# Attention and table-lookup FFN block: the opening work spread over DVE, POOL, ACT and one adding DMA

## The diff under test

DVE normalises the first two tiles of each half of x and POOL the other two. The second low part of the first x half is made before the reciprocal steps of the second half, where it stood behind them. The idle transposes are 28 before the x transposes and 9 behind them, where both were 22. DVE's clearing of four blocks of `p_t` moves to the start, and the first `alibi` behind the low part of the first keys. The casts of the indices go from DVE to ACT, and the lookups of the first head one step back. Eight additions of the output bias on POOL become one DMA, issued from POOL, that adds it to all of `acc`.

```diff
-WARM_UP = 22
+WARM_UP = 28, 9
+SHARED = 2
...
-            sp.dma_start(term[:, 0:HID], b_out.partition_broadcast(P)).then_inc(small_landed, 16)
...
-                pe.wait_ge(xn_ready, 4 * c + 4)
+                pe.wait_ge(xn_ready, (4 - SHARED) * (c + 1))
+                pe.wait_ge(xn_pooled, SHARED * (c + 1))
...
-            keep_warm()
+            keep_warm(WARM_UP[0])
             turn_x(0)
-            keep_warm()
+            keep_warm(WARM_UP[1])
...
-            xn_hi_of(0, (0,))
+            xn_hi_of(0)
             root(1)
-            xn_hi_of(0, (1,))
...
                         exp(n, p, i)
+                        if kind == FIRST and p == 0 and i % 2 == 0:
+                            piece = slice(i // 2 * LUT_PIECE, (i // 2 + 1) * LUT_PIECE)
+                            act.wait_ge(idx_landed, 16)
+                            act.activation(codes[:, piece], w_ffn[:, piece].bitcast(I32),
+                                           ACT.Copy).then_inc(codes_ready, 1)
...
                 if c == 1:
-                    xn_lo_of(0, (0,))
+                    xn_lo_of(0)
                 dve.wait_ge(root_done, c + 1)
...
             def normalise(c):
-                for t in range(4 * c, 4 * c + 4):
+                for t in range(4 * c, 4 * c + 4 - SHARED):
...
+            zero0, zero1 = pt_at(0, 3) + 2 * P, pt_at(1, 7) + 2 * P
+            for part in range(2):
+                dve.memset(p_t[part][:, zero0:zero0 + P].bitcast(F32), 0.0)
+                last = dve.memset(p_t[part][:, zero1:zero1 + P].bitcast(F32), 0.0)
+            last.then_inc(cleared, 1)
             statistics(0)
             normalise(0)
             statistics(1)
-            xn_lo_of(0, (1,))
             normalise(1)
...
-            dve.wait_ge(made, 4 + HEADS)
-            make_alibi(0, 0, 0)
...
             lo_of(0, 0, "k0", 1, 2)
+            dve.wait_ge(made, 4 + HEADS)
+            make_alibi(0, 0, 0)
             lo_of(0, 0, "q1", 0, 3)
...
-                    dve.wait_ge(idx_landed, 16)
-                    dve.tensor_copy(codes[:, piece], w_ffn[:, piece].bitcast(I32)).then_inc(codes_ready, 1)
                     dve.wait_ge(codes_ready, part + 1)
...
-                        if i % 2 == TERM_AT:
+                        if i % 2 == (1 if kind == FIRST and p == 0 else TERM_AT):
                             look_up(n, kind, p, i // 2)
...
+            def normalise(c):
+
+                pool.wait_ge(ln_step, LN_STEPS * (c + 1))
+                for t in range(4 * c + 4 - SHARED, 4 * c + 4):
+                    pool.tensor_scalar(xn[:, t, :], acc[:, t, :], moments[:, t, 0:1], ln[:, 1, t:t + 1],
+                                       ALU.subtract, ALU.mult).then_inc(xn_pooled, 1)
+
+            normalise(0)
             qk_lo(1, 0)
+            normalise(1)
+            pool.wait_ge(xn_ready, 2 * (4 - SHARED))
+            pool.wait_ge(xn_pooled, 2 * SHARED)
+            pool.dma_start(acc[:, :, :], b_out.partition_broadcast(P).unsqueeze(1).broadcast_to((P, NT, HID)), accum_op=ALU.add).then_inc(based, 16)
             qk_lo(2, 1)
             v_lo(1)
-            pool.wait_ge(xn_ready, NT)
-            pool.wait_ge(small_landed, 32)
...
-                        if kind == FIRST and p == 0:
-                            pool.tensor_tensor(acc[:, i, :], acc[:, i, :], term[:, 0:HID],
-                                               ALU.add).then_inc(based, 1)
-                        elif i % 2 == SUM_AT:
+                        if not (kind == FIRST and p == 0) and i % 2 == SUM_AT:
```

More of the change, by code:

```diff
@@ L213, in block_ffn @@
         v_landed, o_landed, stored = sem("v_landed"), sem("o_landed"), sem("stored")
+        xn_pooled = sem("xn_pooled")
         xn_turned, scores_done, p_turned = sem("xn_turned"), sem("scores_done"), sem("p_turned")
@@ L523, in turn_x, with keep_warm @@
                     last.then_inc(xn_turned, 1)
-            def keep_warm():
-                for _ in range(WARM_UP):
+            def keep_warm(times):
+                for _ in range(times):
                     pe.transpose(ps_t[:, 0, 0:P], ident[:, :], ident[:, :])
             pe.wait_ge(made, 3)
-            keep_warm()
+            keep_warm(WARM_UP[0])
             turn_x(0)
-            keep_warm()
+            keep_warm(WARM_UP[1])
             pe.wait_ge(xn_lo, 2)
@@ L854, in look_up @@
                 if kind == FIRST and p == 0:
-                    dve.wait_ge(idx_landed, 16)
-                    dve.tensor_copy(codes[:, piece], w_ffn[:, piece].bitcast(I32)).then_inc(codes_ready, 1)
                     dve.wait_ge(codes_ready, part + 1)
-                elif kind == FIRST and part == 0:
-                    dve.wait_ge(based, NT)
-                else:
+                elif not (kind == FIRST and part == 0):
                     dve.wait_ge(term_added, n * (2 * TERMS) + (p - 1) * TERMS + part)
@@ L864, in look_up @@
                 if kind == FIRST and p == 0:
-                    dve.wait_ge(small_landed, 32)
+                    dve.wait_ge(small_landed, 16)
                 dve.tensor_scalar(target, codes[:, piece], column(entry, n, p), column(table, n, p),
@@ L885, in add_out @@
                 dve.wait_ge(unit_used, no - 1)
-                dve.wait_ge(based, NT)
+                dve.wait_ge(based, 16)
                 rows = acc[:, 2 * c:2 * c + 2, :].rearrange("p t h -> p (t h)")
```

## The computation

```python
xn = _layernorm(x, axis=-1)
qkv = xn @ qkv_w + qkv_b
scores = jnp.einsum('bhid,bhjd->bhij', q, k) + _alibi_mask(s, NUM_HEADS)[None]
ctx = jnp.einsum('bhij,bhjd->bhid', jax.nn.softmax(scores, axis=-1), v)
attn = ctx @ out_w + out_b
h = jax.nn.silu(xn @ lut[gate_idx].T) * (xn @ lut[up_idx].T)
x = x + attn + h @ lut[down_idx].T
```

## Baseline

| what | value |
|---|---|
| time, median of 3 runs (lowest to highest) | 531.51 us (531.38 to 532.7) |
| the profiled execution | 532.76 us |
| its span in the profile | 530.9 us |
| TensorE (PE) busy | 515.0 us, 97% |
| DVE busy | 410.5 us, 77% |
| POOL busy | 340.6 us, 64% |
| ACT busy | 303.8 us, 57% |
| mean granted TensorE clock | 0.997 |
| DMA, mean | 25 GB/s |

### One profiled run, no edit

The page is one execution under the profiler, slowest core; times in us unless marked ns, Lnnn a source line. Parts: engine busy times, 40 slices in busy tenths (PEclk is TensorE's granted clock), DMA queues, the critical chain, the costliest instruction groups (busy, mean ns, idle before and its releaser), DMA issues.

```text
span 530.9 us, 10648 instructions
## 1 busy us (share of the span) xinstructions
PE 515.0 (97%) x3216; PEld 465.3 (88%) x3216; DVE 410.5 (77%) x1068; ACT 303.8 (57%) x653; POOL 340.6 (64%) x395
## 2 busy tenths in 40 slices
PE   7898999999999999999999999999999999989998
PEld 7687889998999889988998899988998899878897
DVE  6798787888778887878788877897897869764451
ACT  3566665657564846666565656474666556654330
POOL 3475977578676856686757866795658657872400
PEclk8999999999999999999999999999999999999999
DMA  7300100001000100010001000010000000000001
GB/s 269 111 21 1 40 22 21 2 20 41 0 20 20 40 0 20 0 40 20 20 0 38 21 0 20 20 40 0 20 0 0 20 1 2 1 1 1 1 21 59
DMA packets 7429, 13.14 MB, mean 25 GB/s; under 512 B 1008, under 2 KB 3184, under 8 KB 7280
## 3 DMA queue, kind: packets, MB, share of 16 engines
q1 hardware_dynamic: 7408, 12.88, 7.4%
HBM read 11.83 MB, written 1.05 MB: 24 GB/s over the span
## 4 chain that ended last, share of the span: by engine, by line
POOL 41%; issue 34%; PE 18%; DVE 4%; ACT 1%; POOLq 1%; DMA 1%; DVEq 0%; ACTq 0%
POOL w_ffn L1028 16%; POOL work L1003 15%; POOL pad L1002 3%; POOL qk_w_lo L983 3%; PE ps_s L393 2%; PE ps_s L394 2%; PE ps_s L395 2%; PE ps_u L393 2%; PE ps_u L395 2%; PE ps_u L394 2%; POOL o_w_lo L1017 2%; POOL v_w_lo L988 1%; PE ps_t L512 1%; PE ps_t L395 1%; PE ps_t L394 1%
## 5 line engine op out<-in xcount | busy, mean ns | idle before, releaser
L1028 POOL TENSOR_TENSOR w_ffn<-w_ffn,term 128x1088 f32<-128x1088 f32 x60 | 152.6, 2543 | 0.0
L659 ACT ACTIVATE work<-work,neg_max 128x128 f32<-128x128 f32 (+7 forms) x128 | 98.7, 771 | 35.0 <-DVE neg_max L846 34.9
L666 ACT ACTIVATE p_t_hi<-ps_t 128x512 fp32r<-128x512 f32 (+1 forms) x192 | 86.2, 484 | 37.0 <-PE ps_t L512 35.5
L879 DVE TENSOR_TENSOR p_t_lo<-ps_t,p_t_hi 128x512 fp32r<-128x512 f32 (+1 forms) x192 | 98.9, 542 | 7.9 <-ACT p_t_hi L666 7.8
L1003 POOL TENSOR_SCALAR work<-work,inv_sum 128x128 f32<-128x128 f32 (+7 forms) x128 | 102.2, 799 | 0.0
L846 DVE CUSTOM_DVE_ANT_0 work<-ps_s,alibi 128x128 f32<-128x128 f32 (+7 forms) x128 | 96.1, 751 | 4.1 <-issue 4.1
L1002 POOL TENSOR_TENSOR pad<-entry 128x1 f32<-128x1 f32 x128 | 26.7, 208 | 102.8 <-DVE inv_sum L873 102.3
L512 PE MATMUL ps_t<-ident,work 128*128 128x128 f32 x576 | 84.6, 273 | 7.2 <-DVE p_t_lo L879 6.1
L512 PEld LDWEIGHTS ps_t<-ident,work 128*128 128x128 f32 x576 | 68.5, 140 | 15.5 <-DVE p_t_lo L879 3.9
L393 PE MATMUL ps_u<-p_t_hi,v_hi 128*128 128x512 f32 x192 | 69.5, 362 | 0.0
L393 PE MATMUL ps_s<-qk_hi 128*128 128x256 f32 (+2 forms) x192 | 67.3, 350 | 1.4 <-DVE neg_max L846 1.4
(11 more groups left out here) (125 smaller groups left out, 1171.6 us busy)
## 6 DMA issues: line engine op xcount, KB each, us to landing
qk_raw<-w_qk SPq DMA_DIRECT2D x16, 256.0 KB, 2.6
w_ffn<-idx SPq DMA_DIRECT2D x1, 2176.0 KB, 11.4
v_raw<-w_v SPq DMA_DIRECT2D x8, 256.0 KB, 2.6
o_raw<-w_o SPq DMA_DIRECT2D x8, 256.0 KB, 2.5
out<-acc SPq DMA_DIRECT2D x8, 128.0 KB, 1.7
acc<-x SPq DMA_DIRECT2D x2, 256.0 KB, 2.9
acc<-x SPq DMA_DIRECT2D x1, 512.0 KB, 5.1
term<-b_out SPq DMA_DIRECT2D x1, 128.0 KB, 6.3
```

The lines of the kernel that those rows point to most:

```text
L659: act.activation(slot(i), slot(i), ACT.Exp, bias=neg_max[:, col:col + 1], scale=-1.0, accum_out=row_sum[:, col:col + 1]).then_inc(exp_done, 1)
L666: act.activation(p_rows(0, i, g), ps_t[:, room, 0:len(turned(i, g)) * P].rearrange("p (j q) -> p j q", q=P), ACT.Copy).then_inc(p_hi, 1)
L879: dve.tensor_tensor(p_rows(1, i, g), ps_t[:, room, 0:len(turned(i, g)) * P].rearrange("p (j q) -> p j q", q=P), p_rows(0, i, g).bitcast(F3 ...
L1028: pool.tensor_tensor(piece, piece, term[:, :], ALU.add).then_inc(term_added, 1)
```

## Expected

TensorE's unchanging work was taken to bound the middle, so gains in the first 36 us carry through: 531.5 - 2.1 (start) - 1.8 (first head) = 527.6 us, range 524.8 to 530.8.

## Timing with the edit

Run time stayed within half a per cent, down by 0.22%.

| | before | changed |
|---|---|---|
| time, median of 18 runs (lowest to highest) | 531.49 us (531.17 to 534.12) | 530.83 us (529.48 to 531.96) |
| the profiled execution | 532.76 us | 529.54 us |
| its span | 530.9 us | 527.8 us |
| TensorE busy | 515.0 us | 512.4 us |
| DVE / ACT / POOL busy | 410.5 / 303.8 / 340.6 us | 404.7 / 307.2 / 338.2 us |

The ratio of changed to before is 0.9978 (95% interval 0.9968 to 0.9988), a gain of 1.2 us (531.49 x 0.0022). The means differ by as much (531.90 and 530.72 us), the medians by 0.7 us: six of the 18 runs of before lie above 532 us. I had predicted 527.6 us.

The account below looks back on a forecast made before the run.

Parts of the forecast that it names:

- halving the normalisation itself brings little: Start, normalising x: POOL's two tiles were to take about as long as four on DVE, so little gain.
- The start: Up to the first query projection: it was to begin at 10.9 us instead of 12.98, 2.1 us earlier.
- the next query projection keep about 2 us: Second x half: the query projection at 17.62 us was to keep about 2 us of the start's gain.
- the second series of idle transposes: Ahead of the first query projection: 22 took 4.14 us; nine were to cost 9/22 of that, 1.7 us.
- The remaining 0.8 us: Start, on DVE: the second low part turned before the second half's reciprocal chain, so both low parts end near 10.7.
- a small way to the other side: Start: a gap on TensorE lowers the granted clock; named as a smaller risk than the late DMA issue, without a size.
- The first head: First 16 us of it: four casts (3.7 us) leave DVE for ACT; TensorE recovers gaps, 1.8 us counted.
- TensorE's work sets the pace: Middle of the kernel: TensorE leaves almost no gap, and its work does not change.
- a gain is carried to the end: After the first 36 us: whatever TensorE gains there should move the whole remainder forward.
- POOL's eight additions were not what TensorE waited for: First head: POOL loses 8.4 us of additions, which frees it but was not what TensorE waited for.
- the strongest way that I named to the other side: POOL, first head: issuing the 1 MB DMA takes 13 us, delaying head 1's low weights; costs 7 us, giving 534.6 us.

## Afterwards

### Why the prediction was wrong

I predicted 527.6 us, 3.9 under before; the change gave 1.2 us (ratio 0.9978, 0.9968 to 0.9988).

**The main cause: POOL is slow at the normalisation, and that stands on the path.** The step that failed is "halving the normalisation itself brings little, since POOL's two tiles take about as long as four on DVE". Two tiles take POOL 2.56 us; four take DVE 1.38 us. No row stood behind that step. TensorE waits for these tiles twice, since both halves of x go the same way. With the normalisation alone put back on DVE the changed kernel takes 528.38 us, ratio 0.9926 (0.9897 to 0.9954) to before, 2.4 us less by medians and 2.8 by ratios; with POOL's share alone added to the kernel before, the ratio is 1.0046 (1.0028 to 1.0063), 2.4 us slower. The two sizes agree better than they are known: the second has an interval of 1.5 to 3.4 us, and its runs fall in two groups. That is about two thirds of what the rest of the change brought.

The Trainium skill, in GPSIMD Engine Reference (section 4.1, Engine selection), says that elementwise work with one input runs "roughly line-rate" on GpSimd. By that rule POOL's two tiles would have cost about what two cost on DVE. Here the measurement differs: 1281 ns for a tile on POOL, about 450 ns on DVE at the same time, and 346 ns on DVE with POOL out of it (1.38 / 4). The measurement decides.

**The start was mis-sized without POOL too.** The prediction put 2.1 us on it, and had the next query projection keep about 2 us. Of this, 1.26 us was for the second series of idle transposes, 4.14 us long in the profile, which ended that much after DVE's low part was there (12.98 - 11.72). In that execution the clock was granted at half (1.2 GHz) from 8.9 to 12.3 us, just while the series ran; at 2.4 GHz nine take 1.15 us. The new counts alone, in the kernel before, give 531.35 us, against 531.50 us for before in its 28 runs with a mean clock of 0.999 or 1.000: nothing. In the 22 of 50 runs of before with less (532.62 us) they win 1.3 us, since none of their own 12 runs had that. So the term is worth 1.0 us over the mix of executions (ratio 0.9982): the profiled execution of before was one of the slower ones. The remaining 0.8 us was for DVE making its second low part earlier. Beside the new counts alone, with the clock high in both traces, the rest of the change without POOL's share brings the first projection from 11.73 to 11.04 us but the next only from 16.39 to 16.20. DVE makes both low parts ahead of the second half's normalisation in either order: the reciprocal steps start later (10.90 against 10.19 us), and the normalisation starts at 11.69 against 11.59. So 0.2 us is kept, where I had about 2.

**The clock came back as a cost in the changed kernel.** I named it as a small way to the other side. TensorE idles 2.84 us for POOL ahead of the first x transposes. In the changed kernel's trace the clock stayed high; in that of the kernel which differs from it only by the bias additions back on POOL, it was granted at 0.57 from 8.9 to 12.3 us after a wait of 2.40 us for POOL, the eight x transposes took 1.94 us in place of 1.06, and the next query projection came 0.78 us later. Of the changed kernel's 18 runs, 13 had a mean clock of 0.997 or less, a median of 530.85 us against 530.38 in the other five, though the two groups overlap. With the normalisation on DVE that wait is 0.87 us, and all five runs had 1.000. So up to some 0.5 us of the 2.4 us above may be this; it was not tried apart. The Trainium skill, TensorE: Matmul & The Clock Gate (Part 1), has the same two levels, 1.2 GHz for an idle and 2.4 GHz for a busy TensorE, and says that the point of the switch varies from run to run; the runs here agree, as one kernel's mean clock differs between its runs (0.996 to 1.000 for before).

**The first head was undersized.** I took 1.8 us there, for 3.7 us of casts leaving DVE. In the traces with the clock high it is 2.7 us: from the query projection near 16 us, the first on x's second half, to the second mask of the second head, the kernel before with the new counts takes 29.88 us (16.39 to 46.27), the changed kernel with the normalisation on DVE 27.15 (16.20 to 43.35). The casts and the later step of the lookups are most of it: the stretch takes 29.34 us with both put back, and in whole runs they are worth 1.6 to 1.8 us (532.66 us, ratio 1.0008). Another 0.6 us is that POOL's additions no longer slow two of the four lookups. What I left out is that DVE and POOL slow each other: the first cast and lookup took 1.55 and 1.70 us before, beside a subtraction of 1.78 us on POOL, where the same take 0.74, 0.85 and 1.28 us apart. The Trainium skill, GPSIMD Engine Reference (section 8, Key points), says that GpSimd shares its SBUF interfaces with VectorE and contends with some of its instructions; the trace agrees.

**What held.** TensorE's work sets the pace behind the first head, and a gain is carried to the end: 3.07 us at 44 us, 3.1 us at the end. POOL's eight additions were not what TensorE waited for once the casts had left DVE: with them back in place of the DMA the time is 530.71 us, the same. POOL issued the DMA in 1.76 us, not the 13 us of the strongest way that I named to the other side, and then still waited 3.44 us for the high part of the next weights, so that way did not come.

The sum for all but POOL's share, 3.9 us, is what the kernel with the normalisation on DVE shows (0.0074 x 531.5 = 3.9). That is luck: its parts are 0.2 us at the start for 2.1, 2.7 us in the first head for 1.8, and the rest is that before has slower executions, at less than full clock, and this kernel had none in its five runs. Against the 28 runs of before with a mean clock of 0.999 or 1.000 it gains 3.1 us (531.50 - 528.38).

### What to carry to other kernels

Split work between engines by the rate at which each runs that very instruction, not by another of the same shape, and put the slower engine's share where nobody waits. Where TensorE waits twice for the same split, the error counts twice, and its idle time can cost clock on top. Moving an instruction up in one engine's list helps what waits for that instruction, but not what waits for the end of the list. Before a term is read from one profiled execution, see what clock was granted in that stretch and where that execution stands among the runs.

### What the runs showed of the hardware

- On POOL a tensor_scalar that subtracts one per-partition number and multiplies by another took 1204 to 1355 ns for 128x256 f32; the one that multiplies by a per-partition number and by a constant took 470 ns for the same shape. Which of the differences (the subtraction, the second per-partition operand, or that it reads one buffer and writes another) makes it was not tried.
- POOL's first pair of tiles took as long as its second (2.56 and 2.55 us), though DVE was busy for 2.42 us beside the first and 1.70 us beside the second: no sign that DVE beside it is the reason.
- A 1 MB DMA that adds, issued from POOL, took 1.76 us to issue and 17.9 us to land.
- At the start of the program the granted clock reads 1.00 while TensorE runs 7 transposes of 128x128 f32 to the microsecond; later, at 1.00, it runs 12. In one trace (normalisation on DVE, 22 and 22 idle transposes) the 7 to the microsecond last until 11 us. The mean clock leaves this out.
- With 28 and 9 idle transposes in place of 22 and 22 the kernel before spread over 0.3 us (531.19 to 531.50, 12 runs), where it had spread over 3.7 us (531.27 to 534.99, 21 runs).
